# One SiLU of ScalarE placed half a slot earlier in a software-pipelined Mamba-2 layer

### What does this kernel compute?

```python
proj = jnp.einsum('bld,pd->blp', hidden_states, in_proj_w)
gate, hbc, dt = proj[..., :I], proj[..., I:I + CONV_DIM], proj[..., -H:]
pad = jnp.pad(hbc, ((0, 0), (K - 1, 0), (0, 0)))          # K = 4
conv = conv_bias
for k in range(K):
    conv = conv + pad[:, k:k + L, :] * conv_weight[:, k]
xBC = jax.nn.silu(conv)                                   # split into x, Bm, Cm
dt_p = jax.nn.softplus(dt + dt_bias)
dA = jnp.exp(dt_p * -jnp.exp(A_log))
# per step: state = state * dA + (dt_p * x) B^T ; y = state C ; then y + x * D
yn = (yg * lax.rsqrt(var + EPS)).reshape(B, L, I) * norm_weight
out = jnp.einsum('bli,di->bld', yn * jax.nn.silu(gate), out_proj_w)
```

### What does the change do?

The SiLU of tile 5 of the next stage leaves the first half of slot c=3, where it stood behind `step_decay` and ahead of gate tile 8, and goes into slot c=2, behind `gated` and ahead of `decays`. Nothing else changes; no instruction is added or taken away by hand, on any engine.

```diff
-        SILU = ((0,), (1, 2), (3, 4), (5,))
+        SILU = ((0,), (1, 2), (3, 4, 5), ())
...
                 if exists(gi, j + 1):
                     step_decay(act, *chunk_of(gi, j + 1))
-                if nxt and 5 in SILU[c]:
-                    convolved(act, *nxt, 5)
                 if nxt:
                     tile(act, *nxt, TILES[c][0])
...
                 gated(act, gi, j)
+                if nxt and 5 in SILU[c]:
+                    convolved(act, *nxt, 5)
                 if x == 0 and c == 0:
                     act.wait_ge(m4_nwk, gi + 1)
                     act.wait_ge(m4_op, gi * CG + 1)
```

### Where does the old version spend its time?

One profiled execution on the slowest core, in us unless ns is written; L12 is line 12 of the kernel. 1 busy time (PEld: TensorE's weight loads), 2 busy tenths in 40 slices (PEclk: granted clock), 3 DMA queues, 4 the chain that ended last, 5 costly groups with the idle time before them and its releaser, 6 DMA issues.

```text
span 4427.4 us, 62775 instructions
## 1 busy us (share of the span) xinstructions
PE 3811.0 (86%) x21328; PEld 1913.2 (43%) x21328; DVE 2844.1 (64%) x4571; ACT 2291.2 (52%) x3974; POOL 1786.5 (40%) x1454
## 2 busy tenths in 40 slices
PE   6799995998899648999999999999999966756699
PEld 3344442333333224555555555555555533432344
DVE  6522223674576357888888898888889866566322
ACT  5422222455456436667666676766676644442222
POOL 5400000000000006778787877777787864420000
PEclk9799997889889879999999999999999988897899
DMA  3100001101100010000000000000000010005100
GB/s 108 44 1 0 0 7 35 20 1 21 20 1 1 10 56 12 19 17 7 29 1 24 12 24 13 24 13 13 23 7 23 1 60 1 26 1 137 41 10 19
DMA packets 67429, 97.53 MB, mean 22 GB/s; under 512 B 14081, under 2 KB 39689, under 8 KB 67098
## 3 DMA queue, kind: packets, MB, share of 16 engines
q1 hardware_dynamic: 67100, 93.47, 7.8%
HBM read 77.77 MB, written 6.88 MB: 19 GB/s over the span
## 4 chain that ended last, share of the span: by engine, by line
PE 63%; DVE 15%; issue 8%; ACT 6%; POOL 3%; SPq 3%; DMA 2%; DVEq 0%; POOLq 0%; ACTq 0%
PE psum L332 14%; PE psum L333 13%; PE psum L334 13%; PE psum L1282 3%; PE psum L1259 3%; DVE arena L1425 2%; PE psum L1272 2%; PE psum L2255 2%; PE psum L2243 2%; PE psum L2251 2%; PE psum L2212 2%; SPq L1205 1%; ACT xn L218 1%; PE psum L2234 1%; DVE x L1940 1%
## 5 line engine op out<-in xcount | busy, mean ns | idle before, releaser
L332 PE MATMUL psum<-xt_hi,arena 128*128 128x512 f16 (+1 forms) x2272 | 878.4, 387 | 81.3 <-DVE arena L538 24.3
L333 PE MATMUL psum<-xt_lo,arena 128*128 128x512 f16 (+1 forms) x2272 | 876.3, 386 | 0.0
L334 PE MATMUL psum<-xt_hi,arena 128*128 128x512 f16 (+1 forms) x2272 | 874.7, 385 | 0.0
L2038 POOL TENSOR_TENSOR arena<-arena 128x1024 f16<-128x1024 f16 x256 | 515.3, 2032 | 193.2 <-DVE arena L1850 148.9
L1215 POOL TENSOR_TENSOR rs<-sd,epsc 128x1 f32<-128x1 f32 x16 | 8.8, 548 | 1204.8 <-DVE sd L1469 1204.8
L1425 DVE TENSOR_REDUCE arena<-psum 128x1 f32<-128x512 f32 (+3 forms) x608 | 367.4, 654 | 188.6 <-PE psum L1262 114.7
L332 PE MATMUL psum<-arena 128*128 128x512 f16 (+1 forms) x1152 | 417.7, 367 | 82.1 <-DVE arena L2810 36.3
L1381 ACT ACTIVATE arena<-psum 128x512 f32<-128x512 f32 x576 | 324.4, 598 | 274.9 <-PE psum L1272 181.0
L333 PE MATMUL psum<-arena 128*128 128x512 f16 (+1 forms) x1152 | 417.0, 366 | 0.0
L334 PE MATMUL psum<-arena 128*128 128x512 f16 (+1 forms) x1152 | 416.7, 366 | 0.0
L332 PEld LDWEIGHTS psum<-xt_hi,arena 128*128 128x128 f16 x2272 | 225.5, 99 | 334.9 <-DVE arena L538 27.3
(11 more groups left out here) (310 smaller groups left out, 7771.7 us busy)
## 6 DMA issues: line engine op xcount, KB each, us to landing
arena<-m_wi SPq DMA_DIRECT2D x64, 320.0 KB, 2.9
arena<-arena SPq DMA_DIRECT2D x128, 64.0 KB, 2.5
arena<-m_wo SPq DMA_DIRECT2D x32, 256.0 KB, 2.6
arena<-out SPq DMA_DIRECT2D x6, 768.0 KB, 5.9
x<-L_attn_x SPq DMA_DIRECT2D x4, 1024.0 KB, 8.7
out<-x SPq DMA_DIRECT2D x4, 1024.0 KB, 4.3
arena<-gate_wT SPq DMA_DIRECT2D x16, 224.0 KB, 2.5
arena<-up_wT SPq DMA_DIRECT2D x16, 224.0 KB, 2.5
```

Source lines behind the costliest of these rows:

```text
L332: nc.tensor.matmul(out, lh, rh, start=start, stop=False)
L333: nc.tensor.matmul(out, lh, rl, start=False, stop=False)
L334: return nc.tensor.matmul(out, ll, rh, start=False, stop=stop)
L2038: nc.gpsimd.tensor_tensor(m4_ar[:, q], heads[q].broadcast_to([P, HG, P]), m4_le.unsqueeze(1).broadcast_to([P, HG, P]), ALU.mult).then_inc( ...
```

### How long did it take before?

| what | value |
|---|---|
| time, median of 3 | 4424.54 us (4424.27 to 4429.2) |
| the profiled execution | 4429.2 us, span 4427.4 us |
| TensorE busy over the span | 3811.0 us, 86% |
| ScalarE busy over the span | 2291.2 us, 52% |
| 1690 to 3550 us (inside this layer): TensorE, VectorE, ScalarE, GpSimd busy | 1769.62, 1586.65, 1279.77, 1447.37 us of 1860 |
| granted TensorE clock there | 0.99 |
| in it, weight loads of the transposes (L2234) waiting for the SiLU (L1773) | 12.8 us in 15 and 4.8 us in 9 times |
| in it, transposes (L2234) waiting for VectorE's state (L1997) | 47.2 us in 29 times |

### What did the forecast say?

TensorE was taken to set the pace, busy 1769.6 of 1860 us in the layer. Stalls less time taken back cost some 6.5 us a group, 39 in six steady groups plus 6 in the others: +45, 4469 us, between 4450 and 4484.

### Faster or slower?

Change in run time: +0.78%.

| kernel | median, us | range, us | ratio to the kernel before |
|---|---|---|---|
| before (4 runs) | 4424.41 | 4416.15 to 4429.2 | |
| after (4 runs) | 4458.55 | 4446.16 to 4459.47 | 1.0078, 95% interval 1.0054 to 1.0102 |

The change makes the kernel slower by 34 us, by the interval 24 to 45. The profiled execution of after took 4461.67 us, with a span of 4459.9 us against 4427.4; one more execution took 4467.06.

What follows compares the result with a forecast made beforehand.

Steps and rivals of the forecast that it cites:

- the length of the chain behind it: ScalarE after tile 5's convolution, slot c=2: SiLU 0.63, exponential table 1.28, first exponential 0.60; 2.6 us with hand-overs before L2223.
- The stall of each stage: TensorE's L2223 in slot c=3 waits for the first exponential: about 1.9, 1.9, 3.4 and 2.2 us.
- What is taken back at the transposes: The transposes' present idle time absorbs part of the stalls: 0.76 us in one stage, 1.5 in another.
- The SiLU that the transposes no longer wait for: The transposes' wait for the SiLU goes, saving TensorE about 0.2 us a stage.
- The sum: Some 6.5 us lost per group; six steady groups 39 us, first and last some 6 together: +45, so 4469 us.
- The other side: VectorE ends its convolution early enough, the stall vanishes, the transposes' SiLU wait goes: 4416 us; faster by over 0.2%: 0.03.

### Why was the prediction right, and where its sum missed?

**The main cause.** The kernel got slower, 4424.4 to 4458.6 us, because ScalarE, which runs in order, now waits for the last convolution of the next stage before it takes the exponentials of the next chunk, and TensorE's cumulative-decay matmuls (L2223) need the first of these. In five groups of heads these matmuls waited 43.5 us for it, once in each of 20 stages; before, not at all. With the SiLU still half a slot earlier but behind the exponentials, the kernel took 4412.6 us against 4416.7 for the kernel before, timed again in turn with it; with it between the two exponentials 4415.8; with a copy of the same size that waits for no convolution in its place 4421.9. None of the three differs from before beyond its interval. The cost needs the wait and the first exponential behind it, both.

**That the SiLU can't start before the convolution ends, and the length of the chain behind it: right.** From the end of the convolution 2.5 to 2.6 us were forecast until the matmuls start. In a stage x=0 of the trace after, the convolution ends at 2235.14 and they start at 2237.77: 2.6. The Trainium skill, "ScalarE: Activation LUTs", section "What ACT_TABLE_LOAD costs", puts a load at about 1283 ns, as this trace does, and adds about 1380 ns of drain to every switch of the table set. The trace doesn't show the drain here: the SiLU ends at 2235.81, the load starts at 2235.83, the exponential at 2237.12, 1.3 us in all. The measurement decides; an estimate with that page's figure for the drain would have made each stall about 1.4 us longer.

**The stall of each stage: right, slightly long.** Forecast for the wait of L2223 were 1.9, 1.9, 3.4 and 2.2 us for x=0 to 3, 9.4 a group; measured 1.67, 1.73, 3.25 and 2.04, 8.7.

**What is taken back at the transposes: the step that failed.** Part of a stall comes back where TensorE used to wait anyway, ahead of its transposes (L2234). Counted on was only the idle time right behind each stall, 0.76 us in x=2 and 1.5 in x=3. Measured were 5.0 us a group (the transposes' waits for VectorE's state fell from 35.2 + 7.4 to 17.6 us in five groups). The missing 2.8 us lie one slot later than the forecast looked, in slot c=0 of the stage x=3. Before, the transposes there waited 3.34 us for VectorE's state:

```profile
2352.98 3.75 POOL L2038 TENSOR_TENSOR arena<-arena 128x1024 f16<-128x1024 f16 x2
2353.05 0.75 DVE L2022 SCALAR_TENSOR_TENSOR arena<-psum,arena 128x512 f32<-128x512 f32 x1 [1.98 <-POOL arena L2052]
2353.72 1.20 DVE L1921 TENSOR_SCALAR arena<-arena 128x30 f32<-128x30 f32 x1
2354.83 1.93 DVE L1922 TENSOR_SCALAR m_t<-arena 128x6 f32<-128x6 f32 x1
...
2360.05 0.75 PE L2234 MATMUL psum<-ident,arena 128*128 128x128 f32 x4 [3.34 <-DVE arena L1997]
```

After, in the same slot, 0.50:

```profile
2371.26 3.76 POOL L2038 TENSOR_TENSOR arena<-arena 128x1024 f16<-128x1024 f16 x2
2371.33 0.75 DVE L2022 SCALAR_TENSOR_TENSOR arena<-psum,arena 128x512 f32<-128x512 f32 x1 [2.99 <-POOL arena L2052]
2372.00 1.20 DVE L1921 TENSOR_SCALAR arena<-arena 128x30 f32<-128x30 f32 x1
2373.11 0.16 DVE L1922 TENSOR_SCALAR m_t<-arena 128x6 f32<-128x6 f32 x1
...
2376.36 0.66 PE L2234 MATMUL psum<-ident,arena 128*128 128x128 f32 x4 [0.50 <-DVE arena L1997]
```

Two things make 2.6 of the 2.8 us. VectorE comes to this point 0.9 us earlier against TensorE's L2223 in the same slot (2353.51 before, 2372.66 after: L2022 starts 0.46 us ahead of it before, 1.33 after). And L1922, a VectorE instruction six columns wide, lasts 0.16 us and not 1.93, which is 1.8 us. The first is what a stall gives back: TensorE stood still, VectorE and GpSimd did not. The second is in part luck. L1922 was long in all five groups before and short in all five after, but with the SiLU behind both exponentials, where nothing stalls, it was short in two groups of five, and the same wait of the transposes was then 1.51 us and not 3.50:

```profile
2086.50 1.93 DVE L1922 TENSOR_SCALAR m_t<-arena 128x6 f32<-128x6 f32 x1
...
2091.73 1.12 PE L2234 MATMUL psum<-ident,arena 128*128 128x128 f32 x4 [3.50 <-DVE arena L1997]
```

```profile
2331.71 0.16 DVE L1922 TENSOR_SCALAR m_t<-arena 128x6 f32<-128x6 f32 x1
...
2334.95 0.66 PE L2234 MATMUL psum<-ident,arena 128*128 128x128 f32 x4 [1.51 <-DVE arena L1997]
```

Why the stall goes with the short L1922 stays open.

**The SiLU that the transposes no longer wait for: the wait went, its worth is not shown.** Forecast were 0.2 us a stage. Before, the weight loads of the transposes waited 8.7 and 2.7 us for it in five groups; after, not at all. Without the stall (the SiLU behind or between the exponentials) five groups, less the time lost to the clock, take 1214.3 and 1214.9 us, against 1218.1 before. But in each of these two kernels L1922 was short in two of the five groups, and before in none. Their six groups with the long L1922 average 243.2 us, from 242.4 to 244.8, against 243.6 before. So no more than 0.4 us a group can be put down to the SiLU, and groups of one kernel differ by more.

**The clock: a term that was missing.** No change of the clock was in the sum. In five groups TensorE's busy time grew by 7.3 us for the same instructions. It ran at half clock, 1.2 of 2.4 GHz, in nine stretches after and in five before; in windows of 2 us these lost 15.3 and 8.5 us. Before, four of the five stretches lay at the transposes' wait of 3.34 us, once a group, and the fifth behind one of 2.44:

```profile
2360.00:2364.00 4.00, 3.94 (x13) 0.57 0.00 0
```

After, that wait is 0.50 us, and two stalls a group, of 3.25 and 2.04 us, stand in its place. The windows behind one stall of 3.25 us, which ended at 2358.00 (columns: window, length, busy and count of TensorE, of its weight loads, VectorE, ScalarE and GpSimd, granted clock, DMA share, GB/s):

```profile
2354.00:2358.00 4.00, 0.76 (x2) 1.00 0.00 0
2358.00:2362.00 4.00, 4.00 (x17) 0.57 0.02 4
2362.00:2366.00 4.00, 4.00 (x24) 1.00 0.00 0
```

Of the ten stalls of 3.25 or 2.04 us in the first trace of after, eight were followed by a stretch with a clock of 0.55 to 0.68; none of the ten of about 1.7 us was; the ninth stretch stood behind a wait of the transposes of 2.43 us. A second trace of the changed kernel lost 15.4 us in nine such stretches too; the four traces without the stalls lost 8.5, 8.5, 12.0 and 6.8. The Trainium skill, "TensorE: Matmul & The Clock Gate", section "HAM oscillation — how this bites in real kernels", describes a kernel that runs its matmuls at half clock behind each wait for a DMA; in this trace eight of these ten stalls, which are waits for ScalarE, end so. No run here held the stalls and changed the clock, and the traces without stalls differ by 5 us among themselves, so the share of the clock, some 1.4 us a group, is read from the traces and not shown by an experiment.

**The sum.** Forecast were 6.5 us for a steady group (9.4 of stalls less 2.2 and 0.8, which is 6.4), measured 5.6: 8.7 of stalls, less 5.0 at the transposes, 0.6 of other waits, 1.4 of clock. These give 5.7, with nothing left for the SiLU. From the first L2223 of the layer to the last the trace took 1960.9 us against 1923.2 before, 37.7 more, and 1960.3 in the second trace of the changed kernel; the forecast of 45 is for this stretch. Five groups hold 28.1 of the 37.7, the other three 9.6. Outside this stretch, where nothing was changed, the six traces took from 2482 to 2504 us by themselves, so a few executions place the whole time only roughly: 4458.6 us is 34 us above the four runs of before, and 42 above the 4416.7 of its 25 later runs. The forecast of 4469 us is 10 us above the measured 4458.6. That it lies so near is in part luck: the clock made up for half of what it missed at the transposes.

**The other side.** Named as the way to a faster kernel was that VectorE, less behind a stalled TensorE, would end its convolution early enough for the stall to vanish. In the steady groups it did not: in the last stages x=0 and x=2 of the steady groups the stalls were 1.67 and 3.25 us as in the first. VectorE did catch up, but one slot later, at the idle time of x=3.

### What carries over to other kernels?

On an engine that runs in order, an instruction with a late producer charges its wait to everything behind it: look up what stands behind the new place and which engine wants that next, and keep the results that the bound engine wants first ahead of the late wait. When a stall of the bound engine is priced, follow the other engines on to the next point where the bound engine waited for them, beyond the slot of the stall, since they gain what it loses. Two extra table loads a stage on an engine with slack cost nothing here, a wait of 2.4 to 3.1 us a stage in the wrong place 34 us. And where a short instruction comes in two lengths for no known reason, compare only stretches in which it had the same length.

### What did the runs show of the hardware?

A tiny VectorE instruction took 0.16 or 1.93 us beside the same two GpSimd operations. L1922 works on 6 columns; over the 8 groups its median is 1.93 us before and 0.16 after (columns of the view of one line: shortest, median, longest in ns). Before:

```profile
L1922 DVE TENSOR_SCALAR m_t<-arena x8: 158/1926/1927, 1639.8 to 3336.3; 128x6 f32<-128x6 f32 x8
```

After:

```profile
L1922 DVE TENSOR_SCALAR m_t<-arena x8: 157/158/1927, 1640.8 to 3376.2; 128x6 f32<-128x6 f32 x8
```

GpSimd's L2038 runs twice beside it, 128x1024 elements each time, 3.75 us together. In the slow case shown above the second began at 2354.83, as L1922 did, and ended at 2356.73, with L1922 ending at 2356.76. In the fast one the second began at 2373.12, and L1922, which started at 2373.11, was done at 2373.27. So in both it starts at the boundary between the two, 1.85 us behind the start of the pair, and either lasts as long as the second or is done at once. L1921 ahead of it, 30 columns wide, takes 1.20 us and ends both times within 0.05 us of the end of the first. In the 48 groups of the six traces L1922 was long 23 times, and ended each time within 0.05 us of the end of the second. This fits a VectorE instruction held until the running GpSimd one ends; which side of the boundary it falls on, no run here explains. The Trainium skill, "GPSIMD Engine Reference", section "1. Specifications", says that GpSimd shares its SBUF interfaces with VectorE, with contention for some kinds of VectorE instruction. These lines fit that, but no run here removed the GpSimd operations, so the cause is argued and not shown.
